# Attention's transfers regrouped: loads on GpSimd's queue, turned maxima through DRAM, one transfer per fold and spread

### What does this kernel compute?

```python
def _msa(x, w_qkv, w_proj):
    b, n, d = x.shape                      # 4, 1024, 256
    qkv = (x @ w_qkv).reshape(b, n, 3, H, DK)          # H = DK = 16
    q = qkv[:, :, 0].transpose(0, 2, 1, 3)
    k = qkv[:, :, 1].transpose(0, 2, 1, 3)
    v = qkv[:, :, 2].transpose(0, 2, 1, 3)
    attn = jnp.einsum('bhnd,bhmd->bhnm', q, k) * (1.0 / np.sqrt(DK))
    attn = jax.nn.softmax(attn, axis=-1)
    y = jnp.einsum('bhnm,bhmd->bhnd', attn, v)
    y = y.transpose(0, 2, 1, 3).reshape(b, n, d)
    return y @ w_proj
```

### Which lines change?

The loads of units 2 and up are issued by GpSimd instead of SyncE, with semaphores of their own for the first two units. The turned maxima are stored to DRAM in one transfer and fetched as one transfer of two rows for each head, in place of sixteen from SBUF to SBUF. The four transfers that fold the denominators become one, and so do the four that spread them. The last maximum of the next unit is taken in the ninth half step (s = 8) and not the tenth, with one more maximum computed before the stage, and the reciprocal is taken one half step earlier.

```diff
--- before.py
+++ after.py
@@ -96,7 +96,7 @@
         pads_sent = sem("pads_sent")
         first_sums = First(sem, first_in, first_loaded, projs, opening.residuals[0])
         with ExitStack() as both:
-            att = attention_buffers(sem, lambda *a: sb(both, *a))
+            att = attention_buffers(sem, lambda *a: sb(both, *a), dr["tops"])
             with ExitStack() as ctx:
                 gate_and_project(nc, sem, lambda *a: sb(ctx, *a), lambda *a: ps(ctx, *a), io, dr, ident, gates, gates_in, opening, att)
             with ExitStack() as ctx:
@@ -1035,16 +1035,12 @@
 
     def fold(self, sp, w):
 
-        rows = P // self.PARTS
         sp.wait_ge(self.oed, w + 1)
-        for part in range(self.PARTS):
-            at = part * 2 * DK + DK
-            sp.dma_start(self.den[w % 2][part * rows:(part + 1) * rows, :],
-                         self.oe[w % 2][at:at + 1, :].rearrange("o (a b) -> o a b", b=self.FOLD)).then_inc(self.den_in, 16)
+        sp.dma_start(self.den[w % 2][:], self.oe[w % 2][DK:P:2 * DK, :].rearrange("o (a b) -> o a b", b=self.FOLD)).then_inc(self.den_in, 16)
 
     def invert(self, dve, w):
 
-        dve.wait_ge(self.den_in, (w + 1) * self.MOVES)
+        dve.wait_ge(self.den_in, (w + 1) * 16)
         dve.reciprocal(self.inv[w % 2][:], self.den[w % 2][:]).then_inc(self.inverted, 1)
 
     def spread(self, sp, w):
@@ -1053,14 +1049,11 @@
         sp.dma_start(self.rden[w, :].rearrange("(a b) -> a b", b=self.FOLD), self.inv[w % 2][:]).then_inc(self.inv_out, 16)
         sp.wait_ge(self.yd, w)
         sp.wait_ge(self.inv_out, (w + 1) * 16)
-        for part in range(self.PARTS):
-            at, n = part * 2 * DK, L // 2
-            sp.dma_start(self.rd[at:at + DK, :],
-                         self.rden[w:w + 1, part * n:(part + 1) * n].to_broadcast([DK, n])).then_inc(self.rd_in, 16)
+        sp.dma_start(self.rd[:], self.rden[w, :].rearrange("(a n) -> a n", a=self.PARTS).unsqueeze(1).to_broadcast([self.PARTS, 2 * DK, L // 2])).then_inc(self.rd_in, 16)
 
     def normalise(self, pool, w):
 
-        pool.wait_ge(self.rd_in, (w + 1) * self.MOVES)
+        pool.wait_ge(self.rd_in, (w + 1) * 16)
         pool.tensor_tensor(self.oe[w % 2][:], self.oe[w % 2][:], self.rd[:], ALU.mult).then_inc(self.yd, 1)
 
     def store(self, sp, w):
@@ -1090,24 +1083,23 @@
     PIECES = 2 * BT
     MAXIMA = 2 * PIECES
     TOPS = 3
-    TURN = 5
+    TURN = 9
     Q = 32
-    PER = MAXIMA // BT
-    EARLY = (BT - TURN) * PER
+    EARLY = 2 * (2 * BT - TURN)
     LOADS = 2 * 2 * len(STACK) * 16 + 16
-    TOP_ROWS = 2 * 2 * 4 * 16
+    TOP_ROWS = 2 * 16
 
     def rows(self, a, h, n):
 
         return a[h * self.BASE:h * self.BASE + n]
 
-    def load(self, eng, u, of_q, of_k):
+    def load(self, eng, u, of_q, of_k, loaded):
 
         for h in range(2):
             for n, (pq, pk) in enumerate(self.STACK):
                 at = slice(h * self.BASE + n * DK, h * self.BASE + (n + 1) * DK)
-                eng.dma_start(self.qst[u][at, :].bitcast(F32), of_q(pq, h)).then_inc(self.ld[u], 16)
-                eng.dma_start(self.kst[u][at, :].bitcast(F32), of_k(pk, h)).then_inc(self.ld[u], 16)
+                eng.dma_start(self.qst[u][at, :].bitcast(F32), of_q(pq, h)).then_inc(loaded, 16)
+                eng.dma_start(self.kst[u][at, :].bitcast(F32), of_k(pk, h)).then_inc(loaded, 16)
 
     def tops(self, dve, w):
 
@@ -1122,25 +1114,26 @@
     def store_top(self, eng, w):
 
         eng.wait_ge(self.topT, w + 1)
+        eng.dma_start(self.tops_d[w, :, :, :].rearrange("c i j -> i c j"), self.turned[w % 2][:]).then_inc(self.top_out, 16)
+        eng.wait_ge(self.top_out, (w + 1) * 16)
         for h in range(2):
-            for n in range(2):
-                at, c = h * self.BASE + self.ROWS + n, n * self.PIECES + h * BT
-                row = self.qst[w % self.RING][at:at + 1, :].bitcast(F32).rearrange("o (t i j) -> o t i j", t=BT, j=self.Q)
-                for i in range(P // self.Q):
-                    eng.dma_start(row[:, :, i, :], self.turned[w % 2][i * self.Q + c:i * self.Q + c + BT, :]).then_inc(self.rows_in[w % 2], 16)
-
-
-def attention_buffers(sem, sb):
+            at = h * self.BASE + self.ROWS
+            eng.dma_start(self.qst[w % self.RING][at:at + 2, :].bitcast(F32),
+                          self.tops_d[w, :, :, :].rearrange("(n h t) i j -> h n (t i j)", n=2, h=2)[h]).then_inc(self.rows_in, 16)
+
+
+def attention_buffers(sem, sb, tops_d):
     a = Scores()
     a.qst = [sb(f"at_q{i}", [P, L], F32R) for i in range(a.RING)]
     a.kst = [sb(f"at_k{i}", [P, L], F32R) for i in range(a.RING)]
     a.vst = [sb(f"at_v{i}", [P, BT, 2, 2 * DK]) for i in range(a.RING)]
     a.mx, a.top_ = [sb(f"at_mx{i}", [P, a.PIECES, 2]) for i in range(2)], sb("at_top", [P, a.PIECES])
     a.top2, a.turned = [sb(f"at_top2{i}", [P, a.Q], F32R) for i in range(2)], [sb(f"at_topT{i}", [P, a.Q]) for i in range(2)]
-    a.ld = [sem(f"at_load{i}") for i in range(a.RING)]
+    a.first, a.ld = [sem(f"at_first_load{i}") for i in range(2)], [sem(f"at_load{i}") for i in range(a.RING)]
     a.y0_out, a.v_out, a.split_out = sem("gp_y_out"), sem("gp_v_out"), [sem(f"gp_split_out{i}") for i in range(4)]
     a.one_rows, a.red, a.mxmm, a.topT, a.split = (sem("at_" + n) for n in ("ones", "reduced", "maxima", "topT", "top_split"))
-    a.rows_in = [sem(f"at_top_rows{i}") for i in range(2)]
+    a.top_out, a.rows_in = sem("at_top_out"), sem("at_top_rows")
+    a.tops_d = tops_d
     return a
 
 
@@ -1240,9 +1233,9 @@
                 sp.wait_ge(att.one_rows, 2 * att.RING)
                 def part(d):
                     return lambda n, h: d[n, (2 * u + h) * DK:(2 * u + h + 1) * DK, 0:L]
-                att.load(sp, u, part(dr["qs"]), part(dr["ks"]))
+                att.load(sp, u, part(dr["qs"]), part(dr["ks"]), att.first[u])
                 sp.dma_start(att.vst[u][:].rearrange("p t h d -> p t (h d)"),
-                             dr["v"][0:L, u * (4 * DK):(u + 1) * (4 * DK)].rearrange("(t p) n -> p t n", p=P)).then_inc(att.ld[u], 16)
+                             dr["v"][0:L, u * (4 * DK):(u + 1) * (4 * DK)].rearrange("(t p) n -> p t n", p=P)).then_inc(att.first[u], 16)
 
             def chunk(i, prev):
                 if i + 1 < CHUNKS:
@@ -1498,7 +1491,7 @@
                 w, m = n // att.MAXIMA, n % att.MAXIMA
                 nt, kh, h = m // 4, m // 2 % 2, m % 2
                 if m == 0:
-                    pe.wait_ge(att.ld[w], att.LOADS)
+                    pe.wait_ge(att.first[w], att.LOADS)
                 if w:
                     pe.wait_ge(silu3, CHUNKS)
                     if m >= 3:
@@ -1554,7 +1547,7 @@
             n = att.MAXIMA + 2
             for q in range(PARTS):
                 parts(CHUNKS - 1, q)
-                for _ in range(1 if q < 4 else 3):
+                for _ in range(1 if q < 4 else 4):
                     peak(n)
                     n += 1
 
@@ -1569,13 +1562,13 @@
     HALF, QUARTER = L // 2, outputs.QUARTER
     CHUNKS = TOKENS // HALF
     STEPS = 2 * BT
-    TURN = 2 * att.TURN
+    TURN = att.TURN
     EARLY = STEPS - TURN
     TOTAL = (UNITS - 1) * STEPS - EARLY
     BANKS, SLOTS, BUFS = 3, 2, 4
     LAG = 2
     COPY = 2
-    INVERT = 7
+    INVERT = 6
 
     qst, kst, vst, mx = att.qst, att.kst, att.vst, att.mx
     ld = att.ld
@@ -1601,15 +1594,6 @@
 
         @block.sync
         def _(sp):
-            def load(w):
-
-                b, pair, u = w // (H // 2), w % (H // 2), w % RING
-                def part(d):
-                    return lambda n, h: d[n, (2 * pair + h) * DK:(2 * pair + h + 1) * DK, b * L:(b + 1) * L]
-                att.load(sp, u, part(dr["qs"]), part(dr["ks"]))
-                sp.dma_start(vst[u][:].rearrange("p t h d -> p t (h d)"),
-                             dr["v"][b * L:(b + 1) * L, pair * (4 * DK):(pair + 1) * (4 * DK)].rearrange("(t p) n -> p t n", p=P)).then_inc(ld[u], 16)
-
             def load_w2(w):
 
                 i, q, hc = w // RING, w % RING // 2, HID // P // 2
@@ -1630,9 +1614,6 @@
             def unit(w):
                 if w:
                     outputs.fold(sp, w - 1)
-                    if w + 3 < UNITS:
-                        sp.wait_ge(pv, w * STEPS)
-                        load(w + 3)
                 if w % 2:
                     load_w2(w)
                 elif 0 < w <= 2 * E:
@@ -1646,8 +1627,6 @@
                 if w == UNITS - 2:
                     load_first()
 
-            load(2)
-            load(3)
             for dst, src in later:
                 sp.dma_start(dst, src).then_inc(later_in, 16)
             for done in [att.y0_out, att.v_out] + att.split_out:
@@ -1663,6 +1642,18 @@
         @block.gpsimd
         def _(pool):
             g = nc.gpsimd
+
+            def load(w):
+
+                b, pair, u = w // (H // 2), w % (H // 2), w % RING
+                def part(d):
+                    return lambda n, h: d[n, (2 * pair + h) * DK:(2 * pair + h + 1) * DK, b * L:(b + 1) * L]
```

(18 more changed lines are left out.)

### Where does the old version spend its time?

How to read it: one execution, slowest core, us unless ns; L and a number is a source line. 1 busy time by engine, 2 the same in 40 slices (tenths; PEclk the granted TensorE clock), 3 DMA queues, 4 the chain that set the end, 5 groups by cost and what they waited for, 6 DMA issues and landing times.

```text
span 1953.6 us, 32170 instructions
## 1 busy us (share of the span) xinstructions
PE 1663.5 (85%) x11706; PEld 929.9 (48%) x11706; DVE 1271.1 (65%) x2431; ACT 1020.4 (52%) x1705; POOL 242.2 (12%) x409
## 2 busy tenths in 40 slices
PE   7698999899878698797878788788768787999998
PEld 6565656565423233232323233233323245899997
DVE  6899997456656556574565556555656338677774
ACT  3899997343445555464555555455646544222221
POOL 2011111311000000000000000000000017122222
PEclk9899999999867757675676767666878788999999
DMA  3101101495712122121312122121211137666662
GB/s 115 53 18 37 43 18 55 155 294 203 190 39 66 40 58 52 38 68 42 69 37 66 42 48 47 44 62 31 61 45 42 42 88 266 229 205 205 205 205 88
DMA packets 157163, 181.23 MB, mean 93 GB/s; under 512 B 76864, under 2 KB 111168, under 8 KB 157008
## 3 DMA queue, kind: packets, MB, share of 16 engines
q1 hardware_dynamic: 151600, 165.71, 29.7%
q0 software_dynamic: 4432, 13.24, 1.7%
q10 hardware_dynamic: 976, 0.24, 0.1%
HBM read 124.95 MB, written 53.69 MB: 91 GB/s over the span
## 4 chain that ended last, share of the span: by engine, by line
PE 41%; SPq 19%; DMA 6%; DVE 4%; issue 2%; ACT 1%; POOL 0%; POOLq 0%; DVEq 0%; ACTq 0%
SPq L1130 15%; PE at_pacc L1758 11%; PE at_pmx L1733 8%; PE ex_pH L2303 7%; PE ex_pY L2313 7%; PE at_pst L1742 6%; DMA scratch_rden<-at_inv 3%; DMA at_q<-at_topT 3%; DVE at_mx L1706 2%; SPq L1058 1%; SPq L1110 1%; SPq L1109 1%; PE pg_pO L2107 1%; ACT pg_rows L1967 0%; POOL scratch_routed L1932 0%
## 5 line engine op out<-in xcount | busy, mean ns | idle before, releaser
L1706 DVE TENSOR_REDUCE at_mx<-at_pmx 128x2 f32<-128x1024 f32 x490 | 585.8, 1220 | 411.8 <-PE at_pmx L1733 410.4
L1694 ACT ACTIVATE at_p<-at_pst 128x512 f32<-128x512 f32 x1024 | 554.7, 596 | 485.0 <-PE at_pst L1742 472.3
L1733 PE MATMUL at_pmx<-at_k,at_q 48*128 48x512 f32 x980 | 311.6, 631 | 185.6 <-DMA at_q<-at_topT 183.1
L1758 PE MATMUL at_pacc<-at_p,at_v 128*32 128x256 f32 (+1 forms) x3840 | 425.0, 524 | 0.2 <-ACT at_p L1694 0.2
L1733 PEld LDWEIGHTS at_pmx<-at_k,at_q 48*128 48x128 f32 x980 | 116.8, 235 | 487.0 <-DMA at_q<-at_topT 198.3
L1742 PE MATMUL at_pst<-at_q,at_k 50*128 50x512 f32 x1024 | 288.1, 517 | 12.3 <-DMA at_q<-at_topT 6.5
L1742 PEld LDWEIGHTS at_pst<-at_q,at_k 50*128 50x128 f32 x1024 | 166.3, 252 | 47.9 <-ACT at_p L1694 34.1
L1758 PEld LDWEIGHTS at_pacc<-at_p,at_v 128*32 128x32 f32 x3840 | 84.8, 122 | 204.4 <-issue 137.7
L878 PE MATMUL ws_pA<-ident,ws_A 128*128 128x128 f32 x1088 | 149.9, 284 | 24.7 <-ACT ws_A L660 22.0
L1064 POOL TENSOR_TENSOR at_oe<-at_oe,at_rd 128x512 f32<-128x512 f32 x32 | 41.8, 1306 | 1016.3 <-DMA at_rd<-scratch_rden 1016.3
L878 PEld LDWEIGHTS ws_pA<-ident,ws_A 128*128 128x128 f32 x1088 | 119.9, 144 | 84.6 <-ACT ws_A L660 39.7
(11 more groups left out here) (265 smaller groups left out, 1464.2 us busy)
## 6 DMA issues: line engine op xcount, KB each, us to landing
ex_w<-in_L_ffn_w SPq DMA_DIRECT2D x39, 1024.0 KB, 5.5
at_q<-scratch_qs SPq DMA_DIRECT2D x192, 64.0 KB, 2.8
at_k<-scratch_ks SPq DMA_DIRECT2D x192, 64.0 KB, 2.9
ex_row<-scratch_routed SPq DMA_DIRECT2D x39, 258.0 KB, 5.0
scratch_qs<-gp_split SPq DMA_DIRECT2D x16, 512.0 KB, 3.8
scratch_ks<-gp_split SPq DMA_DIRECT2D x16, 512.0 KB, 4.3
scratch_v<-gp_v SPq DMA_DIRECT2D x8, 1024.0 KB, 6.2
at_v<-scratch_v SPq DMA_DIRECT2D x32, 256.0 KB, 3.7
```

What stands on the lines that cost most here:

```text
L1694: a.activation(pt[:, n % BUFS, k % 2, :], pst[(w * 2 * STEPS + k) % BANKS][:], ACT.Exp).then_inc(exped, 1)
L1706: v.reduce_max(mx[w % 2][:].rearrange("p (h n) k -> p h n k", h=2)[:, :, j // 2, j % 2], pmx[n % SLOTS][:], AX.X).then_inc(taken, 1)
L1733: last = nc.tensor.matmul(pmx[n % SLOTS][:, h, :], att.rows(qst[u], h, ROWS)[:, nt * P:(nt + 1) * P], att.rows(kst[u], h, ROWS)[:, kh * HA ...
L1758: last = nc.tensor.matmul(out, vst[u][:, t, h, :], pt[:, n % BUFS - p + first:n % BUFS + 1, h, c * QUARTER:(c + 1) * QUARTER], start=(s == ...
```

### How fast was the old version?

| | |
|---|---|
| time, median of 3 runs | 1948.68 us (1947.71 to 1966.21) |
| the profiled execution's own time | 1955.48 us |
| its span | 1953.6 us |
| PE, DVE, ACT, POOL busy | 85%, 65%, 52%, 12% of the span |
| granted TensorE clock, mean | 0.826 |
| chain that ended last, largest | PE 41%, SPq L1130 15% (SPq in all 19%) |
| VectorE's maxima, L1706 | x490, 1220 ns each |
| PE waiting for the rows of maxima, 700 to 1600 us | 148.9 us, 23 times |
| one DMA instruction of GpSimd (L2224, experts) | 1036 ns |

### Did it help?

The edit saved 19.1% of the run time.

The kernel after took 1582.05 us (median of 4 runs, 1573.91 to 1587.29), the one before 1954.06 us beside it: a ratio of 0.8087, 95% interval 0.8030 to 0.8143. That is 372 us less; 310 were forecast, and the range ended at 1595. Medians and ranges here are over all runs of a kernel, ratios and intervals over those within 1.5% of its fastest.

The account below looks back on a forecast made before the run. TensorE at nearly full clock was to bound attention: 19.5 us of matmuls, 2 to 3 us of small steps and some idle give 23.5 us a unit, 10 less, 31 times: 310 us. Forecast 1640 us, range 1595 to 1750.

Parts of the forecast that it names:

- the stop is made by the queue's issues and ends there: Start of each attention unit: sixteen row transfers make TensorE wait 7 us; with three the stop shrinks to 0 to 1.
- the clock stays full once the stop is gone: Attention: after a stop the clock is 0.50, a half step 2.2 us not 1.2; without stops it should mostly stay full.
- The way to the other side: Attention: clock stays low although nothing waits; a unit then takes 35.6 us and the kernel about 2014 us.
- the length of the unit after: Attention: a unit takes 23.5 us after the change, 10 us less than 33.5, 31 times.
- the term for VectorE's small steps and the doubled values: Attention unit: the chain of small VectorE steps and the doubled values at its start add 2 to 3 us.
- The way of the rows: Attention, turned tile to rows landed: 5.5 to 6.5 us through DRAM, plus up to 1 us for the spread.
- The loads: Attention: loads leave the path's queue; GpSimd's thirteen issues at about 1 us each fit in a unit, with slack.
- The earlier maximum: Attention: TensorE's work left behind the turned tile, 6.2 us, gains a half step, 1.2 us.

### Why was the forecast right in direction and mechanism and too small?

**The cause.** The gain comes from the stop at the start of nearly every unit of attention (29 of 32), where TensorE waited for two rows of maxima. Before, sixteen transfers of 0.68 us of issue each carried them, behind everything else on one queue. TensorE's waits for them fell from 189.6 to 10.2 us, and the granted clock, which fell 27 times in the stage before and twice after, rose in the mean from 0.71 to 0.98, so that the same matmuls took 646 and not 844 us. A unit went from 33.22 to 21.40 us, 31 times: 366 of the 372 us. With the rows through DRAM alone the kernel took 1691 us in place of 1954; with everything but that, 1874 us.

**That the stop is made by the queue's issues and ends there: right.** TensorE had 7.4 us of work behind the turned tile, as reckoned, and 13 stops of at most 1.5 us were left; 0 to 1 us was forecast.

**That the clock stays full once the stop is gone: right, and half of the gain.** Of the 366 us, 198 are matmuls that take less time and 169 are idle time that is gone. Four runs bear on it. With the loads back on SyncE the stops were 0.7 us a unit longer and the unit 2.75. With the sixteen transfers back a unit took 30.59 us at a mean clock of 0.70; with pairs of unread matmuls put into the stop as well it was 25.3 to 26.5 us in most units, and the kernel took 1747 us and not 1874. With single unread matmuls in the stop the clock fell although TensorE was not idle, and nothing was gained (1877 us). So 4 to 5 of the 9.2 us a unit that the sixteen transfers cost, over the kernel after, are the clock: an estimate, 127 us over 31 units by the times, 30.6 less some 25.5 us by the units. By the Trainium skill, "TensorE: Matmul & The Clock Gate", section "HAM oscillation — how this bites in real kernels", in a loop whose passes each wait for a transfer the clock falls again in every pass; the trace agrees, with 27 falls in 31 units before. The run with single matmuls shows that a TensorE that the profile calls busy is not enough to keep the clock.

**The way to the other side, a clock that stays low although nothing waits: it didn't come.** The clock was low twice in attention after, for 10 and 20 us, each time just behind one of the stops left (1.5 and 1.3 us).

**The step that failed: the length of the unit after, 23.5 us forecast and 21.40 measured, and in it the term for VectorE's small steps and the doubled values.** The forecast put 19.5 us for the matmuls at the full rate, 2 to 3 us for the chain of small steps and the doubled values, and the rest, 1 to 2 us, for idle and low stretches. The first came out near: sixteen half steps of 1.24 us are 19.8 us, although a unit has 184 matmuls and not the 192 of the forecast, since one half step adds no values. The second is 0.8 us: an undisturbed unit takes 20.63 us. Of this 0.7 us is at the half step without values and the doubled one behind it, and 0.1 us beside the small steps. I had read the small steps as if they stood in a row with TensorE's work; they take 0.84 us on VectorE and TensorE works on. With half of each of VectorE's reductions left out the undisturbed unit was still 20.55 us, so VectorE doesn't set the pace either. The third was 0.77 us. Of the 2.1 us over-reckoned, 31 times 65 us, some 1.7 are the second term and 0.7 the third, less 0.3 us that the first was short. Without them the sum gives 1575 us, and 1584 with the unit before at the 33.22 us measured and not 33.5.

**The way of the rows: terms too small, a slack that covered them.** Forecast from the turned tile were 5.5 to 6.5 us, of which 2.8 us for the store, 1.4 for two issues and 1.1 for landing, and up to 1 us for the spread in front. In one of the units that still stopped it was 9.0 us: 2.0 us until the spread went out, since the store of the reciprocals before it held the queue 5.2 us, 0.6 for the spread, 4.4 for the store of the maxima, 0.6 for the issues and 1.4 for the landing. The store of the maxima was slow because the single spread ran in front of it, at a DMA share of 0.25 for 3 us, as much as 4 of 16 engines give. With the same bytes spread by four transfers the queue waited 44.1 us for these stores in place of 119.2, and 43.0 us with the store put ahead of the single spread. With the four, no unit but the last took over 0.4 us more than 20.6, and the kernel took 1559 us against 1582: one of the parts of the change, meant as a gain like the others, costs 1.1 to 1.4%.

**The loads: on the path of the new kernel.** GpSimd's thirteen issues took 6.8 us a unit (twelve at 0.49 and one at 0.93 us), half of what I gave them. I had given their move no term of its own in the sum; with them back on SyncE the kernel took 1676 us. The earlier maximum, which I counted at 1.2 us a unit, is worth next to nothing: without it 1590 us, and the intervals of the ratios overlap.

### What carries over to other kernels?

Where an engine stops once in each pass, take the cost of the stop from two windows, one before and one after it, and count both the wait and the slow stretch behind it, once for each pass; then build the new pass up from what an undisturbed stretch shows, and add small steps of other engines only where TensorE's row shows a gap for them. Where a pass gets much shorter, list what the critical queue issues in it and ask which of these now stand in front. And when transfers are merged, look at the DMA share while the merged one runs: three fewer issues saved 1.2 us of the queue, and the merged one, at a DMA share of 0.25, held up the next by 2.4 us.

### What did the runs show of the hardware that I had not expected?

- In the run with single unread matmuls the granted clock fell to 0.50 at 820.8 us, 4 us into matmuls that kept TensorE busy without a gap, one at a time on 48 rows; with pairs on two groups of rows it stayed at 1.00 through the filled stretch. In the kernel before it also stayed at 0.50 for 33 us (697 to 730 us) with TensorE busy throughout.
- One transfer of 256 KB, whose source begins with a dimension of 4, ran at a DMA share of 0.25; four of 64 KB reached 0.51.
- GpSimd issued a plain transfer of 64 KB in 0.48 to 0.50 us, SyncE in 0.42 us; they landed in 3.4 to 3.5 us from GpSimd and in 2.8 to 2.9 us from SyncE. One of 1024 pieces of 256 bytes took GpSimd 0.93 us to issue, and SyncE 0.42 us.
